# Maxima over gathered slots, folded in halves by elementwise maxima in place of one strided reduction

## The chip, the cores and the metric

The kernel runs on one core of one Trainium2 chip. The metric is the time of the kernel on the device in microseconds (us), as the median of several runs. The engines are TensorE (PE), VectorE (DVE), ScalarE (ACT), GpSimd (POOL) and SyncE (SP), each with its own queue of instructions.

## The reference

Eight graphs (`B = 8`) have 1024 nodes with 128 features each. For every node the reference finds its first 25 neighbours by index, takes the elementwise maximum over the feature rows of these neighbours, puts it beside the node's own row, multiplies by a weight matrix, and ends with a relu, a residual sum and a layer norm.

```python
scores = jnp.where(mask, pri, neg_inf)          # mask = adj != 0, pri = -index
vals, idx = jax.lax.top_k(scores, 25)
feats = jax.vmap(lambda x, i: x[i])(X, idx)
feats = jnp.where((vals > neg_inf)[..., None], feats, neg_inf)
agg = feats.max(axis=2)                         # maximum over up to 25 neighbours
agg = jnp.where((degree <= 25)[..., None], jnp.maximum(agg, 0.0), agg)
out = relu(concat([X, agg]) @ W + b)
x = layernorm(x + out)
```

The change touches only how `feats.max` is formed from rows that already lie in SBUF.

## The kernel before

**Work.** Each graph's nodes are sorted by how many neighbours they have and cut into eight tiles of 128 nodes. A tile needs only as many slots (one slot is one neighbour for each of its 128 nodes) as its fullest node: `SLOTS = [14, 7, 5, 4, 3, 3, 2, 1]`. Tile 0 holds its 25 neighbours folded into 14 slots over the partitions. Some last slots, needed by few nodes only, are housed in a free part of another tile's slot (`LAST_SLOT`), so 36 slots are gathered for a graph, and 288 in all.

**Gathers.** `gathers` (L352) runs on POOL. For each graph it goes through the tiles in the order 0, 1, 2, 3, 5, 6, 7, 4 and issues one indirect DMA for each slot (L337): 128 rows of 512 bytes from the table in HBM into the tile `rows`, by indices that DVE has written into `index` in SBUF. Ahead of a graph it waits for the indices (`s_index`), and ahead of each tile for its slots to be free again (`s_free`). There is one `rows` buffer for all graphs.

**Maxima.** On DVE `reduce_head` (L967) makes tile 0: the maximum over 8 slots into `head`, over 3 slots, some folds over the partitions, and at the end, on 32 partitions alone, one over 3 and one over 7 rows of `head`. `reduce_tiles` (L997) makes the others. A tile whose last slot is housed elsewhere has one slot less to reduce, so the counts are 6 (tile 1), 4 (tile 2), 3 (tiles 3 and 4), 2 (tile 5), and single slots in tiles 6 and 7. All these go through one helper on line 736, which reads the slots with a stride:

```python
def reduce_slots(dst, src):
    return v.tensor_reduce(dst, src.rearrange("p k c -> p c k"), AX.X, ALU.max)
```

Each DVE instruction that goes through `step` raises a semaphore, and `step.settle()` makes DVE wait until those so far are done. The semaphore is only DVE's own.

**Order on DVE.** `step_of` (L1079) writes out by hand what DVE does in a step for several graphs at once: the mask of graph n+2 (L820), the late tiles of graph n-1, the search for neighbours of graph n+1 (L871, L744), the split of the maxima into three bf16 parts (L1045, L1051), the classes of graph n+2 (L826 to L836), its permutation (L854), the index (L905), `reduce_head` of graph n, tiles 1 and 2 with the layer norm of graph n-1 between them, and tile 3. The last two steps make a transposed permutation (L963) in place of some of this. Behind the loop the last graph's tiles are finished in four groups, `LAST = [[0], [1, 2, 3], [5, 6, 7], [4]]`, each of which ACT and DVE split in three parts and PE turns (L465), before the last product and layer norm.

Of the kernel before, what the change touches and what calls it, by code (L numbers as in the profile page):

```python
# [7 lines left out]
ALU = mybir.AluOpType  # L8
# [141 lines left out]
def gnn_kernel(nc, x, x_t, table, adj_t, w, bias, const, out):  # L150
    with ExitStack() as ctx:
        def sb(name, shape, dt):
            return ctx.enter_context(nc.sbuf_tensor(name, shape, dt))
# [54 lines left out]
        rows = sb("rows", [P, FIRST[T], C], F32)  # L208
        head = sb("head", [P, 7, C], F32)
        agg = sb("agg", [P, T, C], F32)  # L210
# [81 lines left out]
        def wait(eng, s, value):  # L292

            if not isinstance(value, int) or value > 0:
                eng.wait_ge(s, value)
# [404 lines left out]
        def _(v):  # L700
# [34 lines left out]
            def reduce_slots(dst, src):  # L735
                return v.tensor_reduce(dst, src.rearrange("p k c -> p c k"), AX.X, ALU.max)  # L736

            def top_eights(step, src, left, dst, rounds, others=()):

                others = list(others)  # L740
                for r in range(rounds):
                    for half in range(1 if r == rounds - 1 else 2):
                        if half == 0:
                            made = step(v.max(out=dst[:, 8 * r:8 * r + 8], in_=src))  # L744
                        else:
                            made = step(v.match_replace(out=left, in_to_replace=dst[:, 8 * r:8 * r + 8], in_values=src,  # L746
                                                        imm_value=0.0))
                            src = left
                        if others:
                            step.settle(made - 1)  # L750
                            step(others.pop(0)())
                        step.settle(made)
                assert not others
# [32 lines left out]
            def spare(n, side):  # L786

                with v.If(broken_limit(side)):
                    with v.Fori(0, T) as t:
                        before = v.snap(spare_tiles, min_val=0, max_val=B * T - 1)  # L790
                        v.reg_add(spare_tiles, spare_tiles, 1)
                        step = Steps(s_spare_step)
                        step(v.tensor_copy(sp_keys[:, :], keys[:, bass.ds(t, 1), :].rearrange("p a g -> p (a g)")))
                        step.settle()
                        top_eights(step, sp_keys[:, :], keys_left[:, :], tops[:, GROUP[0]:], V0 // 8)
                        expand(step, GROUP[0], NG)
                        top_eights(step, flat_0, flat_0, near, V0 // 8)
                        step(v.tensor_scalar(sp_index[:, :], near[:, 0:V0],
                                             const_of("offset")[:, bass.ds(n, 1)], None, ALU.add))
                        step.end()  # L800
                        v.sem_inc(s_spidx, 1)
                        step = Steps(s_spare_step)
                        for i in range(S // SPARE):

                            v.wait_ge(s_sprows, before * (16 * S) + 16 * SPARE * (i + 1))
                            step(reduce_slots(head[:, i, :], sp_rows[:, :, :]))
                            step.settle()
                            if i < S // SPARE - 1:
                                v.sem_inc(s_spfree, 1)
                        step(v.tensor_reduce(sp_agg[:, side, bass.ds(t, 1), :].rearrange("p a c -> p (a c)"),  # L810
                                             head[:, 0:S // SPARE, :].rearrange("p k c -> p c k"), AX.X, ALU.max))
                        step.end()
# [64 lines left out]
            def head_groups(step, others):  # L877
                top_eights(step, keys[:, 0, :], keys_left[:, :], tops[:, GROUP[0]:], V0 // 8, others)
# [88 lines left out]
            def reduce_head(step, n):  # L967

                wait(v, s_lo, n)
                v.wait_ge(s_rows[0], 16 * SLOTS[0] * (n + 1))
                r0, r1, r2 = FULL, FULL + N_HALF, SLOTS[0]
                assert r2 - r1 == 3

                last = rows[:, r2 - 1, :]
                made = step(v.tensor_tensor(head[:, 3, :], rows[:, r1, :], rows[:, r1 + 1, :], ALU.max))
                step(reduce_slots(head[:, 0, :], rows[:, 0:r0, :]))  # L980
                step.settle(made)
                for others in (slice(0, THIRD.start), slice(THIRD.stop, P)):
                    step(v.tensor_tensor(head[others, 3, :], head[others, 3, :], last[others, :], ALU.max))
                made = step(reduce_slots(head[:, 1, :], rows[:, r0:r1, :]))
                step.settle(made - 1)
                step(v.tensor_tensor(agg[THIRD, 0, :], head[THIRD, 0, :], last[THIRD, :], ALU.max))
                for i in range(1, 4):
                    step(v.tensor_copy(head[0:32, 3 + i, :], head[32 * i:32 * i + 32, 3, :]))
                step.settle(made)
                step(v.tensor_copy(head[0:64, 2, :], head[64:128, 1, :]))  # L990
                step(v.tensor_copy(agg[96:128, 0, :], head[96:128, 0, :]))
                step.settle(step.done - 1)
                v.sem_inc(s_free[0], 1)
                step(reduce_slots(agg[32:64, 0, :], head[32:64, 0:3, :]))
                step(reduce_slots(agg[0:32, 0, :], head[0:32, :, :]))

            def reduce_tiles(step, n, tiles):  # L997

                made = {}
                for t in tiles:  # L1000
                    v.wait_ge(s_rows[t], 16 * GATHERS[t] * (n + 1))
                    whole = SLOTS[t] - (t in LAST_SLOT)
                    src = rows[:, FIRST[t]:FIRST[t] + whole, :]
                    if whole > 1:
                        made[t] = step(reduce_slots(agg[:, t, :], src))
                    elif whole == 1:
                        made[t] = step(v.tensor_copy(agg[:, t, :], src[:, 0, :]))
                    else:

                        a, b = LAST_SLOT[t][2:]  # L1010
                        step(v.tensor_copy(agg[a:b, t, :], rows[a:b, FIRST[t], :]))
                        step(v.memset(agg[b:P, t, :], 0.0))
                for t, (host, slot, a, b) in LAST_SLOT.items():
                    if max(t, host) in tiles and SLOTS[t] > 1:
                        step.settle(made.get(t))
                        step(v.tensor_tensor(agg[a:b, t, :], agg[a:b, t, :], rows[a:b, FIRST[host] + slot, :], ALU.max))  # L1016
# [62 lines left out]
            def step_of(step, n, side, first=False, late=False, last=False):  # L1079
# [3 lines left out]
                if not first:  # L1083
                    reduce_tiles(step, n - 1, LATE)
                    finish_agg(step, n - 1, 1 - side)
                    free_rows(step, [2] + LATE)
                if first:
                    reduce_head(step, n)
# [23 lines left out]
                if not first:  # L1112
                    if not last:
                        load_flag(n + 1, 1 - side)
                        make_index(step, n + 1, 1 - side)
                    reduce_head(step, n)
                if late:
                    transpose_perm(n, side)
                if not first:
                    layer_norm(step, n - 1, 0)  # L1120
                reduce_tiles(step, n, EARLY[0])
                if not first:
                    layer_norm(step, n - 1, 1)
                free_rows(step, [1])
                if not last:
                    reduce_tiles(step, n, EARLY[1])
                    free_rows(step, EARLY[1])
# [3 lines left out]
            step = Steps()  # L1131
# [10 lines left out]
            with v.Fori(1, B // 2 - 1) as pair:  # L1142
                step = Steps()
# [3 lines left out]
            step = Steps()  # L1147
# [48 lines left out]
```

## Time and profile before

| | us |
|---|---|
| median of 3 runs | 436.68 (436.65 to 436.93) |
| profiled execution: span from the first to the last instruction | 434.60 |
| median less span: what lies around it | 2.08 |
| busy in the span: DVE / POOL / PE / ACT | 330.8 / 301.1 / 274.9 / 225.1 |

A page and a trace of one profiled execution are at hand. Its time is known as its span, and the difference to the median is what lies around the span and between two executions. An engine's busy time does not count waits. In the views a line such as L736 is the line of the kernel's program, and an instruction is named by what it writes and reads (`head<-rows`). "Idle before" is the time in which an engine did nothing ahead of an instruction, with what ended that time.

### The profile page before, as it was taken

The numbers are of one execution on the slowest core, as the hardware profiler recorded it, in microseconds if no ns is written. First come the engines' busy times: TensorE is split into PE (matmuls) and PEld (weight loads), VectorE is DVE, ScalarE is ACT, GpSimd is POOL, SyncE is SP. The second block draws the span as 40 slices with busy tenths as digits, with TensorE's granted clock in tenths as the row PEclk, the third lists the DMA queues.
The fourth block names the chain that finished last, engine by engine and source line by source line (L and its number), as shares of the span: only waits on it lengthen the run. The fifth ranks groups of instructions, "written<-read, shape, count | busy, mean of one in ns | idle before, by whom it ended". The sixth has DMA issues, their size and how long they took to land.

```text
span 434.6 us, 7474 instructions
## 1 busy us (share of the span) xinstructions
PE 274.9 (63%) x2480; PEld 186.9 (43%) x2488; DVE 330.8 (76%) x1061; ACT 225.1 (52%) x292; POOL 301.1 (69%) x304
## 2 busy tenths in 40 slices
PE   0574741899929982559809983599910954192981
PEld 0374541675816572334805563355800432042431
DVE  3598988899998987389968989499928893409745
ACT  1492689538954896049942896259614100410232
POOL 1017877777777777877777777777777777777720
PEclk9988775688975997559965998559975875588597
DMA  8989392186239623864238613142252315231321
GB/s 309 409 322 308 104 375 58 50 320 203 57 99 373 200 57 100 308 191 123 58 98 336 238 55 97 49 137 52 53 150 58 94 48 151 59 88 48 109 69 48
DMA packets 36312, 65.86 MB, mean 152 GB/s; under 512 B 5681, under 2 KB 22449, under 8 KB 36274
## 3 DMA queue, kind: packets, MB, share of 16 engines
q1 hardware_dynamic: 18994, 42.34, 27.1%
q0 software_dynamic: 9216, 18.89, 16.2%
q10 hardware_dynamic: 8064, 4.19, 3.3%
q8 instruction: 15, 0.25, 0.2%
q14 instruction: 23, 0.19, 0.1%
HBM read 61.20 MB, written 4.19 MB: 150 GB/s over the span
## 4 chain that ended last, share of the span: by engine, by line
POOL 49%; DVE 22%; issue 16%; DMA 5%; PE 4%; POOLq 1%; ACT 1%; DVEq 1%; another core or an unknown queue 1%; SPq 0%
POOL rows L337 49%; DVE perm L854 3%; DMA raw<-in_adj_t 3%; DMA rows<-in_table,index 2%; PE bank L465 2%; DVE agg L736 2%; DVE mask L820 2%; DVE tops L871 1%; DVE head L736 1%; DVE near L744 1%; DVE found L746 1%; DVE keys_left L746 1%; DVE tops L744 1%; DVE agg L1016 1%
## 5 line engine op out<-in xcount | busy, mean ns | idle before, releaser
L337 POOL DMA_INDIRECT rows<-in_table,index x288 | 299.2, 1039 | 114.7 <-issue 99.2
L465 PE MATMUL bank<-perm_t,part 128*128 128x512 bf16 x376 | 89.0, 399 | 36.8 <-DVE part L1051 35.5
L465 PEld LDWEIGHTS bank<-perm_t,part 128*128 128x128 bf16 x384 | 38.6, 102 | 85.4 <-issue 46.4
L438 PE MATMUL bank<-bits,perm 128*128 128x128 bf16 x512 | 62.6, 228 | 2.6 <-DVE perm L854 2.6
L439 PE MATMUL bank<-high,perm 128*128 128x128 bf16 x512 | 62.5, 224 | 0.0
L606 ACT ACTIVATE distance<-rank_row,cst 128x1024 f16<-128x1024 f16 x48 | 54.6, 1138 | 3.0 <-ACT y L627 3.0
L736 DVE TENSOR_REDUCE agg<-rows 128x128 f32<-128x384 f32 (+3 forms) x40 | 31.4, 810 | 32.5 <-DMA rows<-in_table,index 32.3
L438 PEld LDWEIGHTS bank<-bits,perm 128*128 128x128 bf16 x512 | 51.4, 100 | 4.8 <-issue 2.9
L439 PEld LDWEIGHTS bank<-high,perm 128*128 128x128 bf16 x512 | 51.5, 101 | 0.1
L610 ACT ACTIVATE perm_t<-distance 128x1024 bf16<-128x1024 f16 x48 | 50.7, 1057 | 1.5
L394 PE MATMUL bank<-pack,mask 128*128 128x17 bf16 x512 | 16.5, 174 | 51.4 <-DVE mask L820 51.4
L479 PE MATMUL bank<-bias_row,ones_row 1*128 1x512 f32 x32 | 29.9, 1031 | 26.0 <-DVE z L1059 12.9
L592 ACT CAST part<-agg 128x1024 bf16<-128x1024 f32 (+2 forms) x11 | 8.9, 812 | 57.3 <-DVEq L1036 57.3
L394 PEld LDWEIGHTS bank<-pack,mask 128*128 128x128 bf16 x512 | 14.9, 101 | 53.0 <-DVE mask L820 44.3
L481 PEld LDWEIGHTS bank<-w_self,xt_in 128*128 128x128 f32 x128 | 26.1, 302 | 21.8 <-issue 21.8
L620 ACT ACTIVATE std<-mean_var,eps 128x4 f32<-128x4 f32 x16 | 4.8, 301 | 52.4 <-DVE mean_var L1067 52.4
L820 DVE TENSOR_SCALAR mask<-raw 128x2048 bf16<-128x2048 int32 x21 | 24.9, 1230 | 7.5 <-issue 3.7
L481 PE MATMUL bank<-w_self,xt_in 128*128 128x128 f32 x128 | 30.5, 412 | 0.0
L854 DVE TENSOR_SCALAR perm<-count,rank 128x1024 bf16<-128x1024 f16 (+2 forms) x72 | 27.4, 453 | 0.0
L627 ACT ACTIVATE y<-z,shift,inv_std 128x128 f32<-128x128 f32 x60 | 24.7, 481 | 3.8 <-ACT y L627 3.8
L597 ACT CAST part<-rest 128x1024 bf16<-128x1024 f32 (+2 forms) x11 | 8.9, 812 | 26.6 <-DVE rest L1045 26.6
L616 ACT COPY agg_t<-bank 128x512 f32<-128x512 f32 x16 | 9.2, 577 | 24.6 <-PE bank L465 24.5
(98 smaller groups left out, 455.3 us busy)
## 6 DMA issues: line engine op xcount, KB each, us to landing
raw<-in_adj_t SPq DMA_DIRECT2D x32, 1024.0 KB, 5.5
rows<-in_table,index POOLq DMA_INDIRECT x288, 2.9
xt_in<-in_x_t SPq DMA_DIRECT2D x8, 512.0 KB
x_in<-in_x SPq DMA_DIRECT2D x8, 512.0 KB, 3.8
out<-y ACTq DMA_DIRECT2D x15, 256.0 KB, 2.7
out<-y SPq DMA_DIRECT2D x1, 256.0 KB, 2.8
cst<-in_const ACTq DMA_DIRECT2D x1, 247.5 KB, 4.9
w_self<-in_w SPq DMA_DIRECT2D x1, 64.0 KB
```

Source lines behind the costliest of these rows:

```text
L337: pool.indirect_dma_start(dst, None, table, bass.IndirectOffsetOnAxis(ap=idx, axis=0)).then_inc(done, 16)
L394: last = nc.tensor.matmul(bits_ps(t // 3)[:, t % 3, j, :], mask[:, j, t * P:(t + 1) * P], pack[:, :], start=True, stop=True)
L438: nc.tensor.matmul(dst, weights, bits[:, t, :, 0:GB], start=(t == 0), stop=False)
L439: last = nc.tensor.matmul(dst, weights, high[:, t, :], start=False, stop=(t == T - 1))
L465: last = nc.tensor.matmul(aggt_ps[h][:, :], part[:, k, r, :], turned, start=(r == 0 and k == 0), stop=(complete and r == tiles[-1] and k = ...
L479: nc.tensor.matmul(out_ps[h][:, :], ones_row[:, :], bias_row[:, :], start=True, stop=False)
L481: last = nc.tensor.matmul(dst, xt_in[:, t * P:(t + 1) * P], w_self[:, :], start=False, stop=False)
L606: nc.scalar.activation(distance[:, t % 2, :], rank_row[:, side, :], ACT.Abs, bias=cst[:, CONST["minus_node"][0] + t:CONST["minus_node"][0] ...
L610: nc.scalar.activation(perm_t[:, side, t, :], distance[:, t % 2, :], ACT.Relu, bias=1.0, scale=-1.0).then_inc(s_permt, 1)
L736: return v.tensor_reduce(dst, src.rearrange("p k c -> p c k"), AX.X, ALU.max)
L820: v.tensor_scalar(mask[:, 2 * q:2 * q + 2, :], raw[:, 2 * q:2 * q + 2, :], 0.0, None, ALU.not_equal).then_inc(s_mask[q], 1)
L854: ins = v.tensor_scalar(perm[:, t, a:b], count[:, a:b], rank[:, t:t + 1], None, ALU.is_equal)
```

## The change

Maxima over four or more slots are folded: the second half of the slots is put onto the first by an elementwise maximum in place, again and again, until three or two slots are left. Three are reduced as before, two by one more elementwise maximum. The 8 slots and the 7 rows of tile 0, the 6 of tile 1 and the 4 of tile 2 go that way, and the 2 of tile 5 by one elementwise maximum.

```diff
+            def halve_slots(step, dst, src, k):
+
+                while k > 3:
+                    h = k // 2
+                    step(v.tensor_tensor(src[:, 0:h, :], src[:, 0:h, :], src[:, k - h:k, :], ALU.max))
+                    step.settle()
+                    k -= h
+                if k == 3:
+                    return step(reduce_slots(dst, src[:, 0:3, :]))
+                return step(v.tensor_tensor(dst, src[:, 0, :], src[:, 1, :], ALU.max))
@@ reduce_head
-                step(reduce_slots(head[:, 0, :], rows[:, 0:r0, :]))
+                halve_slots(step, head[:, 0, :], rows[:, 0:r0, :], r0)
...
-                step(reduce_slots(agg[0:32, 0, :], head[0:32, :, :]))
+                halve_slots(step, agg[0:32, 0, :], head[0:32, :, :], 7)
@@ reduce_tiles
-                        made[t] = step(reduce_slots(agg[:, t, :], src))
+                        made[t] = halve_slots(step, agg[:, t, :], src, whole)
```

## Rows read from the trace of the kernel before

**Rows 1.** The page: busy time of each engine, share of the span, instructions.

```profile
PE 274.9 (63%) x2480; PEld 186.9 (43%) x2488; DVE 330.8 (76%) x1061; ACT 225.1 (52%) x292; POOL 301.1 (69%) x304
```

**Rows 2.** Windows (start:end, length, busy of each engine), first to last gather.

```profile
29.90:416.60 386.70, 252.56 (x2272) 172.30 (x2278) 305.64 (x971) 203.98 (x263) 299.20 (x288) 0.75 0.45 140
```

**Rows 3.** Line 337, the gathers on POOL: ns minimum/median/maximum, first and last start.

```profile
L337 POOL DMA_INDIRECT rows<-in_table,index x288: 940/944/3157, 29.9 to 415.6; - x144
```

**Rows 4.** Waits: who waited for what, us in total, times, longest.

```profile
DVE agg L736 <- DMA rows<-in_table,index: 32.3, 9, 7.5
```

**Rows 5.** End of the chain that ended last: start, us, what.

```profile
406.89 3.66 DMA rows<-in_table,index
...
414.35 4.04 PE bank L465 x18
```

**Rows 6.** DVE's groups by line and shape: busy us, mean ns, idle before.

```profile
L736 DVE TENSOR_REDUCE head<-rows 128x128 f32<-128x1024 f32 x8 | 15.3, 1916 | 0.0
...
L736 DVE TENSOR_REDUCE agg<-head 32x128 f32<-32x896 f32 x8 | 13.6, 1704 | 0.3
...
L736 DVE TENSOR_REDUCE agg<-rows 128x128 f32<-128x768 f32 x8 | 11.6, 1452 | 0.0
...
L736 DVE TENSOR_REDUCE agg<-rows 128x128 f32<-128x512 f32 x8 | 8.1, 1018 | 0.4 <-DMA rows<-in_table,index 0.4
...
L736 DVE TENSOR_REDUCE head<-rows 128x128 f32<-128x384 f32 x8 | 4.7, 593 | 0.2
...
L736 DVE TENSOR_REDUCE agg<-rows 128x128 f32<-128x256 f32 x8 | 3.3, 411 | 0.0
```

**Rows 7.** The same view: elementwise operations with two inputs in SBUF.

```profile
L1051 DVE TENSOR_TENSOR part<-rest,part 128x1024 bf16<-128x1024 f32 x7 | 8.6, 1230 | 2.2 <-ACT part L597 2.2
...
L1016 DVE TENSOR_TENSOR agg<-agg,rows 32x128 f32<-32x128 f32 x16 | 4.6, 289 | 0.5
...
L1051 DVE TENSOR_TENSOR part<-rest,part 128x384 bf16<-128x384 f32 x2 | 1.1, 558 | 1.2 <-ACT part L597 1.2
```

**Rows 8.** Timeline of POOL in four places: start, us, what, idle before.

```profile
112.10 0.94 POOL L337 DMA_INDIRECT rows<-in_table,index  x1 [0.30 <-issue]
...
138.71 1.49 POOL L337 DMA_INDIRECT rows<-in_table,index  x1 [0.30 <-issue]
...
207.57 0.94 POOL L337 DMA_INDIRECT rows<-in_table,index  x1 [0.31 <-remote]
...
318.83 1.03 POOL L337 DMA_INDIRECT rows<-in_table,index  x1 [0.30 <-issue]
```

**Rows 9.** Timeline of DVE in the same four places.

```profile
111.94 1.95 DVE L736 TENSOR_REDUCE head<-rows 128x128 f32<-128x1024 f32 x1
...
138.23 1.14 DVE L1045 SCALAR_TENSOR_TENSOR rest<-agg,low,part 128x896 f32<-128x896 f32 x1
...
207.56 0.33 DVE L979 TENSOR_TENSOR head<-rows 128x128 f32<-128x128 f32 x1 [0.54 <-issue]
...
318.75 0.61 DVE L1016 TENSOR_TENSOR agg<-agg,rows 32x128 f32<-32x128 f32 x2
```

**Rows 10.** Gathers on the chain that ended last, beside masks (first four) and splits.

```profile
128.32 1.99 POOL rows L337
130.62 1.53 POOL rows L337
...
226.32 1.83 POOL rows L337
228.45 1.97 POOL rows L337
...
239.58 1.75 POOL rows L337
...
285.24 1.67 POOL rows L337
287.21 1.92 POOL rows L337
```

## The prediction

> **What bounds the kernel now.** By busy time DVE leads, 330.8 us against 301.1 for POOL [rows 1], and the change works on DVE. That order misleads. The chain that ended last leads back through POOL's gathers, so I cut the span where they begin and end. From the first gather at 29.90 to the end of the last one are 386.70 us, of which POOL is busy for 299.20 with 288 gathers [rows 2, 3]. The remaining 87.5 us are 0.304 us for each gather. Every single row shows an idle time of 0.30 or 0.31 ahead of a gather [rows 8], so nothing is left for a longer wait: **POOL never waits for DVE** for an index or a freed slot. It issues one gather every 0.94 + 0.305 = 1.245 us when nothing disturbs it [rows 3, 8]. The span is thus 29.9 us ahead of the gathers (no maximum over slots comes there), 386.7 us of gathers, and 18.0 behind them. In that tail the chain goes from the gather issued at 406.89, the last of tile 3, to a row of PE products that begins at 414.35 [rows 5]. DVE by contrast waits for gathered rows, 32.3 us in 9 places at L736 alone [rows 4]. A faster DVE waits longer in these places. What moves the time is whatever makes a gather on POOL longer or shorter.
>
> And gathers do get longer: the median is 0.944 us, the largest 3.157 [rows 3], and 299.2 - 288 x 0.94 = 28.5 us of POOL's busy time is such excess. The timeline of POOL laid beside that of DVE shows what does it. A gather at 138.71 takes 1.49, and a DVE operation with two SBUF inputs (L1045) runs from 138.23 to 139.37; the gather ends 0.83 us behind it, at 140.20 [rows 8, 9]. An undisturbed gather has 0.82 us left when 0.12 us of it have passed. So the gather **needs something at 0.12 us that DVE holds**, waits for the end of the DVE operation and then runs on. The strided reduction, with one SBUF input, does not hold it: one of 1.95 us runs from 111.94 on, over the 0.12 point of the gather at 112.10, which takes 0.94 [rows 8, 9]. The change replaces operations that do not hold gathers by operations that do.
>
> **DVE's own time.** A reduction costs 1916 ns over 8 slots, 1704 over 7, 1452 over 6, 1018 over 4, 593 over 3, 411 over 2 [rows 6]. For an elementwise maximum over 128, 384 and 1024 elements I take 289, 558 and 1230 ns [rows 7]; the slope between the last two is 672 / 640 = 1.05 ns per element, so 256 elements take 0.424 us and 512 take 0.692. Each settled step begins some 0.03 us behind the one before. Then, for one graph:
> - 8 slots: 512 + 256 + 128 elements, 0.692 + 0.424 + 0.289 + 0.06 = 1.465 against 1.916: 0.45 saved.
> - 7 rows: 384 + 256 + 128, 0.558 + 0.424 + 0.289 + 0.06 = 1.331 against 1.704: 0.37 saved.
> - 6 slots: 384, then a reduction over 3, 0.558 + 0.593 + 0.03 = 1.181 against 1.452: 0.27 saved.
> - 4 slots: 256 + 128, 0.743 against 1.018: 0.28 saved. 2 slots: 0.289 against 0.411: 0.12 saved.
>
> That is 1.49 us for a graph and 12 us of DVE's 330.8. I put its worth for the time at nothing: POOL covers it for all 288 gathers. It is no cover in the tail, but there only tile 5's fold remains (0.12 us), in a group that is not complete before a later gather has landed. The added settles wait on DVE alone and hold nobody else. DVE instructions rise by 6 a graph, 48 in all: ten elementwise maxima and one reduction over 3 stand in place of five reductions.
>
> **What it costs POOL.** Ten elementwise maxima are new in each graph, eighty in all, and each can fall on a gather's 0.12 point. From when on does one hold? An operation begun at 207.56, 0.13 us ahead of the point of the gather at 207.57, did not hold it (0.94). One begun at 318.75, 0.20 ahead of the point of the gather at 318.83, did: it ended 0.29 us after its start [rows 7], 0.09 after the point, and the gather took 1.03 [rows 8, 9]. So the hold lasts for the duration less h, with h between 0.13 and 0.20. If the phase is arbitrary, an operation that holds for e meets a point with the chance e / 1.245 and then costs e / 2 on average, so e x e / 2.49. With h = 0.20:
> - 512 elements: e = 0.49, 0.097 us; 384: e = 0.36, 0.052; 256: e = 0.22, 0.020; 128: e = 0.09, 0.003.
> - 8 slots 0.097 + 0.020 + 0.003 = 0.120; 7 rows 0.052 + 0.020 + 0.003 = 0.075; 6 slots 0.052; 4 slots 0.023; 2 slots 0.003. Sum 0.273 a graph, 2.2 us for eight.
>
> With h = 0.13 the same sum is 0.42 a graph, 3.4 us. I take 2.2: a hold is shown only from 0.20 on, and the last folds of the last graph come behind the gather at 406.89. The phase is not really arbitrary, so I placed two: in graph 3 the 8 slots are reduced right behind the operation at 207.56, and the first fold would run from about 207.82 to 208.51, between the points at 207.69 and 208.94, for nothing; in graph 1 it would run from 111.94 to 112.63 over the point at 112.22, for 0.41. These are ends of one distribution, with a mean near the 0.10 above.
>
> Sum: 434.60 + 2.2 = 436.8 for the span. With the 2.08 us around it, which the median has over this span, 438.9.
>
> One page speaks of this directly. The Trainium skill, SBUF — State Buffer (section "SBUF: two separate sides"), says that VectorE and GpSimd share one pair of ports, that an operation with two SBUF inputs takes it against a GpSimd operation that reads SBUF, and that the winner keeps it for the whole instruction. The trace agrees on who blocks whom (1.49 us at 138.71), but not on the whole instruction, as the gather at 207.57 shows; held from start to end, the eighty would cost 6.4 us instead of 2.2, the second rival below.
>
> **Rivals.**
> 1. **Nothing measurable (0.17).** The folds may mostly fall between the points, as the one placed in graph 3 does, if DVE meets POOL in the same phase in most graphs. At 0.1 us a graph it is 0.8 us: 437.5. For it speaks that placement; against it, that graph 1's first fold alone would pay 0.41.
> 2. **Holding from start to end (0.10).** If folds on `rows` and `head` keep gathers out for all their time, h = 0: 0.692, 0.424, 0.289 and 0.558 squared over 2.49 are 0.192, 0.072, 0.034 and 0.125 us, by graph 0.298 + 0.231 + 0.125 + 0.106 + 0.034 = 0.79, in all 6.4 us: 443.1. Against it stands the row at 207.57.
> 3. **Faster, by re-phasing (0.11).** DVE comes 1.4 us earlier to each mask and split, and these already stretch gathers by different amounts: beside masks two gathers have 1.64 us of excess at 128.32 and 1.92 at 226.32; beside the splits 0.81 at 239.58 and 1.71 at 285.24 and 287.21 [rows 10]. If three graphs' splits came to the lower figure (3 x 0.9) and two graphs' masks too (2 x 0.28), 3.3 us would be won against 2.2 lost: 435.6. It decides once re-phasing gives over 3.1 us. Against it: where DVE waits for rows [rows 4], its phase is set by POOL and the same as before, and a shift may as well go the wrong way.
>
> **How the numbers follow.** A measurement of this kernel can tell 0.2%, 0.87 us, from no change: below 435.8 is faster, above 437.55 slower. The forecast has 0.62; its own spread, from half the holds to h = 0.13 with 0.7 us of re-phasing either way, is 437.1 to 440.8, with some 0.06 of the 0.62 below the bound. Rival 1 lies on the bound and I count it as the same, rival 2 as slower, rival 3 as faster. So slower 0.56 + 0.10 = 0.66, same 0.06 + 0.17 = 0.23, faster 0.11. The range reaches from within rival 3 to above the forecast's upper end and leaves out rival 2 and half of rival 3: 435.7 to 441.2.
>
> **What would show it.** Right: reductions over 8, 7, 6, 4 and 2 gone from L736, 1.4 to 1.5 us less DVE time a graph, DVE's waits for rows longer by about that; gathers still 0.30 us apart, and their mean up from 299.2 / 288 = 1.039 us by 2.2 / 288 = 0.008, with the new excess on gathers whose 0.12 point falls into a fold. The first gather stays at 29.9 and the tail at 18.0. Wrong: a fold over a 0.12 point beside a gather of 0.94; a wait of POOL other than 0.30; a tail that is shorter; or excess beside masks and splits that moves by more than that beside folds.

## The result and the profile after

The changed kernel took 442.82 us (median of 4 runs, 439.27 to 443.56) against 436.66 (4 runs, 436.31 to 436.93): **slower, by a ratio of 1.0123** (95% interval 1.0084 to 1.0162). The way was forecast; the size was not, and 442.82 lies above the range of 435.7 to 441.2. The runs of the changed kernel also spread over 4 us where those of before spread over 0.6. In the 17 to 23 runs of the kernel before on each of three chips that followed its spread was 1.7 to 3.9 us, with medians of 436.68 to 436.90.

The profiled execution spans 440.63 us, 6.03 more than before. First the page's busy line, then the gathers by source (ns minimum/median/maximum, POOL's idle time ahead of them, and, as the last line, who waited for their rows), then the window from first to last gather. "Issue" is idle time in which the engine waited for nothing that the profile shows, and "remote" is idle time that the profile puts down to another core or an unknown queue; here every one of these waits between two gathers is 0.30 or 0.31 us.

```profile
PE 277.2 (63%) x2488; PEld 187.4 (43%) x2488; DVE 318.1 (72%) x1109; ACT 225.1 (51%) x292; POOL 306.0 (69%) x304
```

```profile
L337 POOL DMA_INDIRECT rows<-in_table,index x288: 940/944/3739, 30.0 to 420.5; - x144
its engine sat idle before it (us, times) until:
  issue: 98.9, 236
  remote: 15.2, 50
  DVEq L1004: 0.6, 2
...
  DVE agg L736: 45.0, 10
```

```profile
29.96:421.53 391.57, 253.58 (x2274) 171.97 (x2272) 292.59 (x1018) 203.45 (x262) 304.09 (x288) 0.74 0.45 138
```

DVE is 12.7 us less busy (318.1 against 330.8 in [rows 1]), and POOL is 4.9 us busier with the same 288 gathers: 304.09 against 299.20 [rows 2]. Nothing else happened to POOL: 391.57 - 304.09 = 87.5 us of idle time is again 0.30 for each gather. DVE's waits for gathered rows at L736 grew from 32.3 [rows 4] to 45.0, which is where its saving went. The end, from the last gather on, is 440.63 - 421.53 = 19.1 us long, 1.1 more than before.

The folds, from DVE's groups by line and shape:

```profile
L742 DVE TENSOR_TENSOR rows<-rows 128x256 f32<-128x256 f32 x16 | 6.8, 426 | 4.8 <-DMA rows<-in_table,index 4.6
L742 DVE TENSOR_TENSOR rows<-rows 128x512 f32<-128x512 f32 x8 | 5.5, 682 | 0.0
...
L747 DVE TENSOR_TENSOR agg<-rows 128x128 f32<-128x128 f32 x16 | 4.6, 289 | 0.3
L742 DVE TENSOR_TENSOR head<-head 32x384 f32<-32x384 f32 x8 | 4.4, 547 | 0.3
L742 DVE TENSOR_TENSOR rows<-rows 128x384 f32<-128x384 f32 x8 | 4.2, 528 | 0.0
```

They cost what was estimated from [rows 7]: 0.682, 0.547 and 0.528, 0.426 and 0.289 us. And they hold gathers as forecast. In graph 1 (timelines of POOL, then of DVE) the first fold of 8 slots runs from 110.35 to 111.03 over the 0.12 point of the gather at 110.51, which takes 0.39 us more and ends 0.81 us behind the fold:

```profile
110.51 1.33 POOL L337 DMA_INDIRECT rows<-in_table,index  x1 [0.30 <-remote]
...
353.44 3.74 POOL L337 DMA_INDIRECT rows<-in_table,index  x1 [0.30 <-remote]
```

```profile
110.35 1.14 DVE L742 TENSOR_TENSOR rows<-rows 128x512 f32<-128x512 f32 x2
...
352.57 0.99 DVE L742 TENSOR_TENSOR head<-head 32x384 f32<-32x384 f32 x2
353.60 0.28 DVE L747 TENSOR_TENSOR agg<-head 32x128 f32<-32x128 f32 x1
353.81 3.24 DVE L974 TENSOR_SCALAR perm_t<-rank_row,cst 128x1024 bf16<-128x1024 f16 x8
```

The gather at 353.44 is something else. It takes 3.74 us and ends at 357.18, 0.13 behind the end (357.05) of a row of eight operations that DVE does right behind graph 6's last fold: the transposed permutation. The same stretch of before, POOL and DVE:

```profile
350.27 1.29 POOL L337 DMA_INDIRECT rows<-in_table,index  x1 [0.30 <-remote]
351.87 1.28 POOL L337 DMA_INDIRECT rows<-in_table,index  x1 [0.30 <-issue]
353.45 1.16 POOL L337 DMA_INDIRECT rows<-in_table,index  x1 [0.30 <-issue]
```

```profile
350.95 3.23 DVE L963 TENSOR_SCALAR perm_t<-rank_row,cst 128x1024 bf16<-128x1024 f16 x8
```

There the row of eight cost three gathers 0.35, 0.34 and 0.22 us; now one gather is kept out through all of it, for 2.80. The kernel before already had such a case beside another row. Its longest gather, the 3157 ns of [rows 3], lies beside two masks (POOL, then DVE):

```profile
48.67 3.16 POOL L337 DMA_INDIRECT rows<-in_table,index  x1 [0.31 <-issue]
```

```profile
49.36 2.35 DVE L820 TENSOR_SCALAR mask<-raw 128x2048 bf16<-128x2048 int32 x2
```

It ends at 51.83, 0.12 behind the end of the second mask (51.71): it was not let in between the two.

The Trainium skill, GPSIMD Engine Reference (section "Key points"), names both kinds of VectorE operation that contend with GpSimd for SBUF: those with two SBUF inputs and those in a 2-port mode. The trace agrees on the first kind (0.39 us at 110.51). The row of eight has one input tensor and holds gathers too (2.80 us at 353.44). It runs faster than the folds, 472 ns for 1024 elements against 682 for 512, but no row names its mode.

In the tail the chain goes through the landing of tile 3's last gather, as in [rows 5]:

```profile
411.77 5.09 DMA rows<-in_table,index
...
420.65 9.23 PE bank L465 x42
```

From issue to landing it takes 5.09 us, 3.66 before.

To sort POOL's loss I took each gather's time over 0.942 us and gave it to the DVE operation that ends 0.82 us before the gather's end or, for operations in a row of masks, permutations or transposes, also 0.12 before it. Sums in us of one profile each, with the median of all runs (last column: first gather's start and tail):

| kernel | folds | transposes | masks | splits | permutation | median us | start, tail |
|---|---|---|---|---|---|---|---|
| before | 0 | 1.8 | 11.4 | 9.3 | 3.9 | 436.66 | 29.9, 18.0 |
| changed | 2.3 | 3.4 | 11.6 | 10.2 | 3.9 | 442.82 | 30.0, 19.1 |
| changed, again | 2.1 | 5.6 | 11.1 | 8.9 | 3.9 | 442.91 | 30.8, 20.8 |
| shorter reductions, no folds | 0 | 3.6 | 11.1 | 9.9 | 3.9 | 438.19 | 30.2, 17.8 |
| folds with padding | 3.8 | 6.1 | 11.1 | 8.2 | 3.9 | 445.02 | 30.6, 17.8 |
| folds in pieces | 1.7 | 6.2 | 11.1 | 8.6 | 3.9 | 441.26 | 30.5, 17.9 |
| changed, transposes spaced | 3.1 | 0 | 11.7 | 8.9 | 3.9 | 438.52 | 30.6, 17.9 |
| before, transposes spaced | 0 | 0 | 10.9 | 9.3 | 3.9 | 436.55 | 30.5, 20.0 |
| before, splits in pieces | 0 | 1.8 | 10.8 | 2.0 | 4.3 | 429.37 | 30.0, 18.3 |
| before, splits and masks in pieces | 0 | 1.6 | 2.4 | 2.4 | 3.8 | 425.18 | 30.7, 18.3 |

For the first two rows: 2.3 by the folds, 1.6 by the transposes, 1.1 by masks and splits (0.2 + 0.9), and 1.1 in the tail are 6.1 us, against 6.03 measured. The first gather's start moves by 0.8 us between the two profiles of the changed kernel, so that part of a span owes nothing to an edit; its cause is not known.

### The profile page after: what moved, and what is told of

Its sections match the earlier page's. It is cut to its first block, busy times and chain, and to the rows that moved or that the text cites. A ratio compares the mean times of both kernels' runs of the same rounds, so it can differ in the third digit from the quotient of the medians.

```text
span 440.6 us, 7530 instructions
## 1 busy us (share of the span) xinstructions
PE 277.2 (63%) x2488; PEld 187.4 (43%) x2488; DVE 318.1 (72%) x1109; ACT 225.1 (51%) x292; POOL 306.0 (69%) x304
## 4 chain that ended last, share of the span: by engine, by line
DVE 37%; POOL 33%; issue 14%; DMA 8%; PE 4%; DVEq 2%; ACT 1%; POOLq 1%; SPq 0%; another core or an unknown queue 0%
POOL rows L337 33%; DMA rows<-in_table,index 6%; DVE perm L865 5%; DMA raw<-in_adj_t 3%; DVE tops L882 2%; PE bank L465 2%; DVE near L755 2%; DVE mask L831 2%; DVE found L757 2%; DVE rows L742 1%; DVE high L847 1%; DVE rest L1056 1%; DVE keys_left L757 1%; DVE part L1062 1%; DVE tops L755 1%
## 5 line engine op out<-in xcount | busy, mean ns | idle before, releaser
L337 POOL DMA_INDIRECT rows<-in_table,index x288 | 304.1, 1056 | 114.8 <-issue 98.9
L465 PE MATMUL bank<-perm_t,part 128*128 128x512 bf16 x384 | 91.7, 402 | 35.4 <-DVE part L1062 35.4
L438 PE MATMUL bank<-bits,perm 128*128 128x128 bf16 x512 | 61.5, 226 | 2.6 <-DVE perm L865 2.6
L439 PE MATMUL bank<-high,perm 128*128 128x128 bf16 x512 | 61.5, 222 | 0.0
L479 PE MATMUL bank<-bias_row,ones_row 1*128 1x512 f32 x32 | 30.2, 1039 | 41.5 <-ACT bits L556 22.7
L736 DVE TENSOR_REDUCE agg<-rows 128x128 f32<-128x384 f32 x24 | 14.1, 590 | 45.4 <-DMA rows<-in_table,index 45.0
L481 PE MATMUL bank<-w_self,xt_in 128*128 128x128 f32 x128 | 31.4, 422 | 0.0
L479 PEld LDWEIGHTS bank<-bias_row,ones_row 1*128 1x128 f32 x32 | 7.3, 282 | 44.1 <-ACT bits L556 23.9
```

The lines of the kernel that those rows point to most:

```text
L337: pool.indirect_dma_start(dst, None, table, bass.IndirectOffsetOnAxis(ap=idx, axis=0)).then_inc(done, 16)
L438: nc.tensor.matmul(dst, weights, bits[:, t, :, 0:GB], start=(t == 0), stop=False)
L439: last = nc.tensor.matmul(dst, weights, high[:, t, :], start=False, stop=(t == T - 1))
L465: last = nc.tensor.matmul(aggt_ps[h][:, :], part[:, k, r, :], turned, start=(r == 0 and k == 0), stop=(complete and r == tiles[-1] and k = ...
L479: nc.tensor.matmul(out_ps[h][:, :], ones_row[:, :], bias_row[:, :], start=True, stop=False)
L481: last = nc.tensor.matmul(dst, xt_in[:, t * P:(t + 1) * P], w_self[:, :], start=False, stop=False)
```

## The experiments

Theory 1 is that table: the folds hold gathers for some 2 us, and the rest comes from where DVE's other operations fall. Theory 2 is that the folds cause all of it by their holds. Each ratio below is against runs of the kernel before on the same chip.

**The changed kernel again.** No edit.

> The changed kernel once more, for the spread of its time and a second profile. Theory 1 (direct holds of 2.3 us, the rest of the loss comes from where DVE's other port-taking operations fall against the gathers, and so from chance): the times spread by several us again (439 to 444), and this profile, against the first of the changed kernel, has the same 2 to 2.6 us of excess beside the folds, but another sum beside masks (L831), splits (L847, L1056, L1062) and L974, and perhaps another tail than 19.1 us. Theory 2 (the folds themselves hold gathers for all of the 5 us): the time stays within 1 us of 442.8 in all runs.

Measured: 442.91 us (438.68 to 444.57 in 6 runs), ratio 1.0108 (1.0071 to 1.0146). The spread is 6 us, as theory 1 has it and against theory 2, and folds have 2.1 us of excess again. This time both late graphs have a gather kept out, the second one here (POOL, then DVE):

```profile
400.76 3.74 POOL L337 DMA_INDIRECT rows<-in_table,index  x1 [0.30 <-remote]
```

```profile
401.14 3.24 DVE L974 TENSOR_SCALAR perm_t<-rank_row,cst 128x1024 bf16<-128x1024 f16 x8
```

The span, 442.8, also holds a later first gather (30.8) and a tail of 20.8: tile 3's last landing took 5.06, and the 42 PE products, from 421.16 on, took 10.91 us instead of 9.23. By the windows (the third number from the right is the granted clock) TensorE had 0.72 and 0.71 where the first profile has 1.00 in both, that is for part of this stretch the lower of its two levels (1.2 and 2.4 GHz). Ahead of that, from 417 to 420, it was busy for 1.86 of 3.00 us:

```profile
420.00:423.00 3.00, 1.84 (x5) 0.74 (x6) 1.77 (x7) 0.93 (x2) 1.73 (x2) 0.72 0.23 63
423.00:426.00 3.00, 3.00 (x11) 1.20 (x10) 2.00 (x4) 0.81 (x2) 0.00 (x0) 0.71 0.04 11
```

**Phase alone.** The reductions stay, but read fewer slots, which leaves some neighbours out of the maximum.

```diff
-step(reduce_slots(head[:, 0, :], rows[:, 0:r0, :]))
+step(reduce_slots(head[:, 0, :], rows[:, 0:6, :]))
-step(reduce_slots(agg[0:32, 0, :], head[0:32, :, :]))
+step(reduce_slots(agg[0:32, 0, :], head[0:32, 0:5, :]))
-src = rows[:, FIRST[t]:FIRST[t] + whole, :]
+src = rows[:, FIRST[t]:FIRST[t] + {6: 5, 4: 3}.get(whole, whole), :]
```

> The kernel before with reductions that are shorter by what the folds save (6 slots read in place of 8, 5 rows in place of 7, 5 slots in place of 6, 3 in place of 4; the maxima over the slots left out are missing from its output): DVE is about as early as in the changed kernel, but no elementwise maximum with two inputs is added. Theory 1: no excess beside L736, but the excess beside masks, splits and the transposed permutation changes by up to 3 us either way and the runs spread by over 1 us, so 434.5 to 440.5. Theory 2: nothing is held, so the time of before within 0.5 us, 436.2 to 437.2.

Measured: 438.19 us (436.81 to 441.10, 12 runs), ratio 1.0033 (1.0010 to 1.0055). With no fold at all, a DVE that is merely earlier (319.2 us busy, 318.1 in the changed kernel) makes the kernel slower, by 1.3 us of the 6. Theory 2, by which nothing but the folds costs time, falls. The profile has no excess beside L736, but a gather kept out again (POOL, then DVE):

```profile
350.90 3.17 POOL L337 DMA_INDIRECT rows<-in_table,index  x1 [0.30 <-remote]
```

```profile
350.71 3.23 DVE L963 TENSOR_SCALAR perm_t<-rank_row,cst 128x1024 bf16<-128x1024 f16 x8
```

**Holds without the saving.** Behind each fold of 8, 7, 6 and 4 a small reduction with one input fills the time.

```diff
+wide = {8: C, 7: C, 6: C // 2, 4: C // 2}.get(slots)
+if wide:
+    step.settle()
...
+    step(reduce_slots(pad[0:p, 0:wide], src[:, 0:2, 0:wide]))
```

> The changed kernel with a small reduction with one input into a scratch tile behind each fold of 8, 7, 6 and 4, so that DVE is as late as in the kernel before (within 0.1 us for each fold), while every fold stays. Theory 1: the folds' own 1.5 to 3 us of excess, and other excess nearer to that of before: 438.2 to 440.5, with a tail of about 18.0. Theory 2: all of the loss, 441.5 to 443.5.

Measured: 445.02 us (442.98 to 446.96), ratio 1.0185 (1.0160 to 1.0211). Both theories missed. A DVE nearly as late as before (328.1 us busy against 330.8) did not bring back its phase: both late graphs have a gather kept out for over 3 us (6.1 beside the transposes in all), and the folds cost 3.8. The first fold of the 7 rows now meets a gather in the same place in five of the eight graphs, for 0.34 us each time, as here (POOL, then DVE):

```profile
117.53 1.29 POOL L338 DMA_INDIRECT rows<-in_table,index  x1 [0.30 <-issue]
```

```profile
117.45 0.99 DVE L744 TENSOR_TENSOR head<-head 32x384 f32<-32x384 f32 x2
```

**Folds in pieces.**

```diff
-step(v.tensor_tensor(src[:, 0:h, :], src[:, 0:h, :], src[:, k - h:k, :], ALU.max))
+for i in range(h):
+    step(v.tensor_tensor(src[:, i, :], src[:, i, :], src[:, k - h + i, :], ALU.max))
```

> The changed kernel with every halving cut into elementwise maxima over one slot (128 elements) each, 7, 6, 4 and 3 of them in place of 3, 3, 2 and 2. Each holds for under 0.16 us, so a gather can get in between. Theory 1: excess beside the folds falls from 2.3 us to under 1; the rest stays a matter of phase: 437 to 441.5. Theory 2: the loss falls to a fifth with the length of each hold, 437.0 to 438.0 in all runs. If pieces back to back hold like one, the excess beside the folds stays at 2 us or more.

Measured: 441.26 us (439.85 to 441.73), ratio 1.0082 (1.0060 to 1.0105). The time lies in theory 1's range, but the folds still cost 1.7 us where under 1 was expected, and both late graphs have a gather kept out (6.2 beside the transposes). The pieces of one halving follow each other without a settle, and such a row can keep a gather out through several of them, as the one at 52.70 (POOL, then DVE):

```profile
52.70 1.40 POOL L337 DMA_INDIRECT rows<-in_table,index  x1 [0.30 <-issue]
```

```profile
52.40 1.41 DVE L743 TENSOR_TENSOR rows<-rows 128x128 f32<-128x128 f32 x6
```

**Transposes spaced.** The changed kernel with a settle between the eight operations.

```diff
 ins = v.tensor_scalar(perm_t[:, side, t, :], rank_row[:, side, :], ...)
+if t < T - 1:
+    step(ins)
+    step.settle()
```

> The changed kernel with DVE settled between the eight operations that make the transposed permutation (L963, L974 in the changed kernel) in each of the last two graphs, so that 0.03 us lie between them where they ran into each other. Theory 1 (a gather was kept out through the whole row of eight, for 2.8 us, once or twice a run): no gather beside them has more than 0.6 us of excess, their sum falls from 3.4 and 5.6 us to under 2, and the time falls by 1.5 to 4 us, to 439 to 441.5, with a smaller spread. Rival (the row of eight holds by its busy time, spaced or not): the sum stays above 3 us, the time at 442.9.

Measured: 438.52 us (437.80 to 439.67), ratio 1.0051 (1.0036 to 1.0065). That is 4.4 us less than the changed kernel by the medians, more than the 1.5 to 4 expected. Beside the eight operations, now 4.76 us long, no gather is held at all (POOL, then DVE):

```profile
352.76 0.94 POOL L337 DMA_INDIRECT rows<-in_table,index  x1 [0.30 <-remote]
354.01 0.94 POOL L337 DMA_INDIRECT rows<-in_table,index  x1 [0.30 <-issue]
355.25 0.94 POOL L337 DMA_INDIRECT rows<-in_table,index  x1 [0.30 <-issue]
```

```profile
352.20 4.76 DVE L974 TENSOR_SCALAR perm_t<-rank_row,cst 128x1024 bf16<-128x1024 f16 x8
```

They take 565 ns on average instead of 472, so part of the waiting has gone over to DVE. The tail of this profile is 17.9 us, and 1.2 of the 4.6 us between the spans of the two profiles (440.63 and 436.05) are the tail's. The edit also takes away the 1.8 us that the row cost the kernel before, so 438.52 is not the price of the folds alone.

**The last load of x_in late.** SP waits for the last gathered rows.

```diff
 wait(sp, s_z, 2 * n)
+if last:
+    sp.wait_ge(s_rows[4], 16 * GATHERS[4] * B)
 sp.dma_start(x_in[:, :, :], ...)
```

> The changed kernel with SP's last load of x_in (512 KB) held back until the last gathered rows have landed. Theory 1 (the longer tail, 19.1 and 20.8 us against 18.0, comes from tile 3's last gather landing behind that load, which starts beside it): that landing comes under 3.3 us after the gather's start (3.66 before, 5.09 in the changed kernel), the tail is 17.0 to 18.2, the time 440.5 to 442. Rival (the landing is late for another reason, such as the descriptors): the landing and the tail stay as they were, at 19 us or more.

Measured: 440.13 us (439.90 to 441.35), ratio 1.0084 (1.0069 to 1.0100), just below the 440.5 to 442 expected. Tile 3's last gather starts at 411.11 and its reduction at 414.26, 3.15 us later, against 5.11 in the changed kernel (POOL, then DVE). The tail is 17.8. So the load beside it did delay that landing. How far ahead the load starts does not decide it alone: in the kernel with shorter reductions it began 0.75 us ahead of that gather, against 0.61 in the changed kernel, and the landing took 3.65 us, as before. The median fell by 2.8 us, more than the tail's 1.3, but in this profile the transposes also cost only 1.3 us, so the median does not price the edit alone.

```profile
411.11 0.94 POOL L339 DMA_INDIRECT rows<-in_table,index  x1 [0.30 <-issue]
```

```profile
414.26 0.59 DVE L738 TENSOR_REDUCE agg<-rows 128x128 f32<-128x384 f32 x1
```

**Both edits, on the changed kernel and on the kernel before.**

> The changed kernel with both edits. Theory 1: both gains add up, and what is left of the loss is the folds' own 2 to 2.6 us and a chance part beside masks and splits: 437.5 to 440.5. Rival (the folds cost all of it): 442 or more.

> The kernel before with both edits. Theory 1: little beside the transposes to win (1.8 us of excess there, not 3.4 to 5.6), up to 0.9 us in the tail: 435.2 to 437.0, and 2 to 4 us under the changed kernel with both edits, which are the folds' own. Rival: equal to the changed kernel with both edits within 0.5 us, which would mean that the folds' own holds cost nothing.

Measured: 438.66 us (436.98 to 439.85), ratio 1.0039 (1.0025 to 1.0053), and 436.97 (435.91 to 437.63), ratio 1.0001 (0.9990 to 1.0012). The gains did not add up: 438.66 is no less than the 438.52 with the transposes alone. The two kernels are 1.69 us apart, between theory 1's 2 to 4 and the rival's 0.5. In the kernel before, POOL's gathers took 297.0 us instead of 299.2, and the tail 20.0 instead of 18.0.

**Transposes spaced in the kernel before, alone.**

> The kernel before with the transposes spaced and nothing else, as the counterpart of the changed kernel with the transposes spaced (438.52): the two differ by the folds alone, and no row of transposes holds in either. Theory 1: 435.5 to 437.0, so the folds cost 1.5 to 3 us. Rival (the folds' holds cost nothing net): 438 to 439.

Measured: 436.55 us (435.79 to 437.99), ratio 0.9995 (0.9984 to 1.0006). POOL's gathers take 296.6 us, 2.6 less, and the tail is again 20.0: the last graph's transposes last 4.79 us instead of 3.24 and lie between its head and the layer norm that the last products wait for. So here DVE's chain became the end, and the pair with spaced transposes (438.52 against 436.55, 1.97 us) compares a POOL-bound kernel with one that is not any more. It bounds the folds' cost from below; it does not isolate it. (The two ran on different chips.)

**Splits in pieces.** If a gather waits for the end of the operation on its point, shorter settled operations should win time even where they cost DVE more. In the kernel before, the three long two-input operations of the loop are cut in four, here one of them:

```diff
-v.tensor_tensor(part[:, 2, a:b, :], rest[:, a:b, :], part[:, 1, a:b, :], ALU.subtract).then_inc(s_lo, 1)
+for i, j in zip(cuts, cuts[1:]):
+    ins = v.tensor_tensor(part[:, 2, i:j, :], rest[:, i:j, :], part[:, 1, i:j, :], ALU.subtract)
+    if j < b:
+        step(ins)
+        step.settle()
+ins.then_inc(s_lo, 1)
```

> The kernel before, with the three long elementwise operations with two SBUF inputs (L836, L1045, L1051, 1.1 to 1.2 us each) cut into four settled pieces of 0.35 to 0.45 us in the loop. Theory 1 (a gather waits for the end of the operation on its 0.12 point, and POOL is the bound): excess beside these falls from 9.3 us to 2 to 5, and the time by 3 to 6 us, to 431 to 434, though DVE does more work. Rival (DVE's own time counts): DVE's 1.8 us more a graph show up, 438 or more. If pieces hold like one, 436.5 to 437.5.

Measured: **429.37 us** (428.41 to 429.46), ratio 0.9821 (0.9806 to 0.9836). DVE's groups by line and shape, then POOL's line:

```profile
L837 DVE SCALAR_TENSOR_TENSOR high<-bits,base 128x256 bf16<-128x256 bf16 x32 | 13.6, 426 | 0.8
L1062 DVE TENSOR_TENSOR part<-rest,part 128x256 bf16<-128x256 f32 x28 | 11.9, 424 | 2.9 <-ACT part L597 2.2
```

```profile
L337 POOL DMA_INDIRECT rows<-in_table,index x288 | 291.8, 1013 | 114.8 <-issue 99.3 <-remote 14.0 <-DVEq L1027 0.9
```

DVE works 13 us more than before (344.0 against 330.8), POOL's gathers 7.4 us less, and the kernel is 7.3 us faster by the medians, below the 431 to 434 expected. The Trainium skill, VectorE: DVE Perf Modes (section "Rules for kernel authors"), advises to keep the number of chained DVE operations low and to consider restructuring a reduction on a hot path. The trace agrees for DVE's own time: the folds took 12.7 us off it, and the pieces added 13. For the kernel's time both went the other way here, because POOL bounds it and not DVE.

**Splits and masks in pieces**, each quarter of a mask in four settled parts as well.

```diff
-v.tensor_scalar(mask[:, 2 * q:2 * q + 2, :], raw[:, 2 * q:2 * q + 2, :], 0.0, None, ALU.not_equal).then_inc(s_mask[q], 1)
+for i in range(4):
+    j, half = 2 * q + i // 2, slice(i % 2 * HN, i % 2 * HN + HN)
+    ins = v.tensor_scalar(mask[:, j, half], raw[:, j, half], 0.0, None, ALU.not_equal)
...
```

> As the run before, with each quarter of a mask that DVE makes in the loop (L820) cut in four settled pieces as well. Theory 1: excess beside masks falls from 11.4 us by 2 to 5 more, the time to 428 to 433. Rival: DVE's added time (about 1.5 us a graph more) reaches the end by then, and the time is no lower than with the splits alone.

Measured: **425.18 us** (423.97 to 425.63), ratio 0.9726 (0.9709 to 0.9742), below both kernels and below the 428 to 433 expected. Excess beside masks is 2.4 us where it was 11.4 (DVE's group, then POOL's by source):

```profile
L826 DVE TENSOR_SCALAR mask<-raw 128x512 bf16<-128x512 int32 x68 | 30.4, 460 | 5.4 <-issue 3.4 <-DVE agg L1030 0.2
```

```profile
L337 POOL DMA_INDIRECT rows<-in_table,index x288: 939/945/1306, 30.7 to 404.4; - x144
...
  DVEq L1007: 3.7, 1
```

The longest gather is 1.31 us. One wait of 3.7 us for DVE shows that POOL's lead over DVE is nearly used up.

**The changed kernel with splits in pieces and transposes spaced.**

> The changed kernel with the splits in pieces and the transposes spaced. Theory 1: the folds' 2 to 3 us of holds stay, so 1 to 3.5 us above the kernel before with the splits in pieces: 433 to 436.5. Rival (with a busier DVE the folds' 1.5 us a graph now pay): equal to or below that kernel.

Measured: 431.64 us (430.78 to 432.23), ratio 0.9873 (0.9855 to 0.9891), below the 433 to 436.5 expected, but 2.27 us above the kernel before with the splits in pieces, inside theory 1's 1 to 3.5. Its folds have 3.5 us of excess. The other kernel of this pair still has its transposes unspaced, with 1.8 us of excess, so the 2.27 are not the folds alone either.

## Why the prediction was wrong

- **What bounds the kernel**: right. POOL's idle time stayed at 0.30 us a gather, and DVE's saving, 12 us forecast and 12.7 measured, went into longer waits for rows.
- **That folds hold gathers, and the reductions don't**: right, shown at 110.51, and nothing is held beside L736 where reductions alone remain.
- **The folds' term**: 2.2 us forecast, 2.3 and 2.1 in the two profiles of the changed kernel. Over the other kernels with whole folds it is 2.8 to 3.8, depending on the phase; the bounds were 2.2 and 3.4, so 3.8 lies above them. The folds also narrow h: one begun 0.15 us ahead of a gather's point held nothing (0.94 us for the gather at 57.48, while the fold itself took 0.48 instead of 0.41), and one begun 0.20 ahead did (1.16 at 119.69).
- **The step that failed**: "its own spread, from half the holds to h = 0.13 with 0.7 us of re-phasing either way". In place of 0.7 the two profiles of the changed kernel show 2.6 and 2.5 us: POOL lost 4.9 and 4.6 us, of which the folds were 2.3 and 2.1. I weighed a DVE that comes earlier only beside masks and splits, and mostly as a gain (rival 3). The row of eight transposes in each of the last two graphs begins right behind the last fold, and I never laid it beside POOL's timeline; nor the longest gather of [rows 3], which was kept out through two masks at 48.67. Re-phased, the row kept a gather out to its end, once or twice in each of five profiles, for 2.2 to 3.2 us instead of 0.9 a row. In the profile with the late load it did so in neither graph. Spacing that row alone took 4.4 us off. That 438.52 then lies close to the 438.9 forecast for the folds alone is luck in part: the edit also removes the 1.8 us that the row cost before, and the folds cost 3.1 in that profile. The kernel with shorter reductions and no folds shows that a shift of DVE by itself makes the kernel slower, by 0.33%, and not that it makes up the whole of the rest.
- **The tail**, put at no change: it failed in the first profile, by 1.1 us. The load of x_in began 0.61 us ahead of tile 3's last gather instead of 0.38, and the gather's landing came 1.4 us later; holding that load back gave the landing back. Why the landing took 5.1 us in both profiles of the changed kernel, and 3.65 to 4.13 in others with the load beside it, is open. In the second profile the lower clock of TensorE came on top.
- **The rivals**: 1 (nothing measurable) and 3 (faster) fell, as the kernel is slower. Rival 2 gave 443.1, close to the 442.8 measured, but not by its mechanism: the folds' own holds are a third of its 6.4 us.
- **The signs of being wrong**: they did not catch what failed. Folds lay over the point of an undisturbed gather only where they began at most 0.15 us ahead of it, within h. Excess beside masks and splits moved by 1.1 us, less than that beside folds, the gathers' idle time stayed, and the tail grew.

What stays open: in some profiles a gather is let in at the first or third boundary of a row of eight operations, in others not before its end, with starts that differ by hundredths of a microsecond or less: a gather that starts 0.556 us behind the start of the row is let in at the first boundary in the changed kernel, and one that starts 0.557 behind it only at the third in the kernel with shorter reductions. Which of the two happens is not explained here. That the two shortest runs of the changed kernel (439.27, 438.68) had no kept-out gather is likely, but they were not profiled.

## What to carry to other kernels

Where GpSimd issues gathers one after the other and never waits, every DVE operation with two SBUF inputs and every row of operations like the masks can have a price that DVE's busy time does not show; lay the two timelines over each other before trading one kind of DVE operation for another. Shorter operations with a settle between them can be worth more than fewer and longer ones: here 353.6 us of DVE time instead of 330.8 made the kernel 2.7% faster. And an edit that moves an engine in time can cost as much by that as by its own work, so price the rows of operations behind it as well.

## What the hardware did that was not expected

- A gather was kept out through a row of eight DVE operations of 0.47 us each, for 2.80 us (353.44) and up to 3.15, while the same row cost 0.9 us in the kernel before. With 0.03 us between the eight operations no gather was held beside them, in all five profiles with that edit; some of the operations took 0.69 us instead of 0.49.
- Two-input pieces that run into each other (52.70) held a gather through three of them; settled pieces (the splits and masks) held one for at most 0.26 us, less than the length of one piece.
- A gather has two points that matter: two-input operations hold it at 0.12 us (it ends 0.82 behind them), and masks and transposes also at about 0.82 (353.44 ends 0.13 behind the row).
